# First expert of a gathered MLP kernel: partition sums by a product with ones, second matrix loaded by GpSimd, three x prepared ahead, the second sequence's first products in front

**Trace summary.** How to read it: one execution, slowest core, us unless ns; L and a number is a source line. 1 busy time by engine, 2 the same in 40 slices (tenths; PEclk the granted TensorE clock), 3 DMA queues, 4 the chain that set the end, 5 groups by cost and what they waited for, 6 DMA issues and landing times.

```text
span 2790.2 us, 54938 instructions
## 1 busy us (share of the span) xinstructions
PE 2679.8 (96%) x12306; PEld 1208.7 (43%) x12307; DVE 1959.2 (70%) x4919; ACT 930.0 (33%) x1689; POOL 1368.4 (49%) x1619
## 2 busy tenths in 40 slices
PE   2899999999999999999999999999999999999998
PEld 1344444444444444444444444444444444444443
DVE  4577677677777777777777777777766776777676
ACT  4333333333333333333333333333333333333332
POOL 4778717872017872577600577607872677500000
PEclk9899999999999999999999999999999999999999
DMA  4577556865446865658644658646776667444343
GB/s 159 143 135 191 128 134 152 182 150 118 85 94 158 179 147 129 147 126 193 151 84 93 148 126 194 149 83 166 169 150 120 166 126 175 113 92 89 83 98 65
DMA packets 742569, 376.01 MB, mean 135 GB/s; under 512 B 682816, under 2 KB 682944, under 8 KB 733824
## 3 DMA queue, kind: packets, MB, share of 16 engines
q1 hardware_dynamic: 677568, 173.95, 36.6%
q0 software_dynamic: 25984, 130.29, 14.7%
q10 hardware_dynamic: 38976, 71.32, 8.1%
HBM read 174.13 MB, written 33.55 MB: 74 GB/s over the span
## 4 chain that ended last, share of the span: by engine, by line
PE 79%; DMA 6%; DVE 5%; issue 4%; POOL 2%; DVEq 2%; ACT 1%; ACTq 0%; SPq 0%; POOLq 0%
PE o_ps L850 40%; PE z_ps L834 39%; DMA hT<-h 2%; DMA xT<-x 2%; DMA xbuf<-in_x 2%; DVE z_ps L647 1%; DVEq L196 1%; ACT z_ps L472 1%; DVE h L657 0%; ACT x L467 0%; DVE ln L674 0%; DVE y L702 0%; DVE r_ps L673 0%; ACTq L196 0%; POOL wo L340 0%
## 5 line engine op out<-in xcount | busy, mean ns | idle before, releaser
L850 PE MATMUL o_ps<-wo,hT 128*128 x6144 | 1419.7, 381 | 24.0 <-DMA hT<-h 15.7
L834 PE MATMUL z_ps<-wi,xT 128*128 x6096 | 1401.7, 380 | 31.0 <-DMA xT<-x 18.8
L850 PEld LDWEIGHTS o_ps<-wo,hT 128*128 128x128 f16 x6144 | 603.6, 98 | 758.2 <-issue 41.7
L834 PEld LDWEIGHTS z_ps<-wi,xT 128*128 128x128 f16 x6096 | 597.0, 98 | 759.6 <-issue 56.8
L472 ACT ACTIVATE z_ps<-z_ps 128x512 f32<-128x512 f32 x512 | 299.1, 584 | 1760.6 <-DVE z_ps L647 1746.2
L647 DVE SCALAR_TENSOR_TENSOR z_ps<-z_ps,tok,bi_all 128x512 f32<-128x512 f32 x512 | 387.4, 757 | 217.4 <-PE z_ps L834 156.8
L406 POOL TENSOR_TENSOR wi<-staged 128x512 f32<-128x512 f32 x112 | 117.7, 1051 | 646.6 <-DVE r_ps L667 635.5
L657 DVE SCALAR_TENSOR_TENSOR h<-z_ps,tok,h 128x512 f16<-128x512 f32 x512 | 380.2, 743 | 7.4 <-ACT h L478 6.9
L478 ACT ACTIVATE h<-z_ps,tok 128x512 f16<-128x512 f32 x512 | 351.8, 687 | 19.0
L652 DVE SCALAR_TENSOR_TENSOR x<-xbuf,tok,x 128x512 f16<-128x512 f16 (+1 forms) x128 | 121.1, 946 | 189.2 <-ACT x L467 189.2
L702 DVE SCALAR_TENSOR_TENSOR y<-r_ps,rot,y 128x128 f32<-128x128 f32 x512 | 195.2, 456 | 5.0 <-ACT y L485 2.0
(11 more groups left out here) (126 smaller groups left out, 1408.8 us busy)
## 6 DMA issues: line engine op xcount, KB each, us to landing
staged<-in_L_cond_Wi POOLq DMA_DIRECT2D x56, 1024.0 KB, 6.0
staged<-in_L_cond_Wo POOLq DMA_DIRECT2D x56, 1024.0 KB, 6.8
xbuf<-in_x ACTq DMA_DIRECT2D x128, 256.0 KB, 3.6
out<-y ACTq DMA_DIRECT2D x128, 256.0 KB, 3.5
hT<-h SPq DMA_TRANSPOSE x512, 4.2
bi_all<-in_L_cond_bi POOLq DMA_DIRECT2D x7, 1024.0 KB, 9.7
wi<-in_L_cond_Wi SPq DMA_DIRECT2D x4, 1024.0 KB, 8.7
wo<-in_L_cond_Wo ACTq DMA_DIRECT2D x4, 1024.0 KB, 11.4
```

The costliest lines, as they stand in the source:

```text
L834: last = t.matmul(z_ps[:, n, :], xT16[:, j, a, k, :], wi16[:, bass.ds(b, 1), w, k, cs], start=(k == 0 and (a, w) == PASSES[0]), stop=(k == ...
L850: last = t.matmul(o_ps[:, j, :], hT16[:, n, a, c, :], wo16[:, bass.ds(b, 1), w, n * GC + c, :], start=(n == 0 and c == 0 and (a, w) == PAS ...
```

**Timings so far.**

- device time, median of 3 runs: 2797.54 us (2796.03 to 2798.73)
- the profiled execution's own time: 2791.9 us
- its span in the profile: 2790.2 us
- TensorE busy: 2679.8 us (96%)
- VectorE / ScalarE / GpSimd busy: 1959.2 us (70%) / 930.0 us (33%) / 1368.4 us (49%)
- chain of work that ended last: PE 79%, DMA 6%, DVE 5%, issue 4%, POOL 2%
- mean rate of the DMA engines: 135 GB/s

**Task.**

```python
Wi_b, Wo_b = Wi[expert_idx], Wo[expert_idx]      # one expert for each sequence
h = gelu(einsum('bsh,bhi->bsi', x, Wi_b) + bi_b)   # exact gelu
r = einsum('bsi,bih->bsh', h, Wo_b) + bo_b + x
y = (r - mean(r)) * rsqrt(var(r) + 1e-12) * gamma_b + beta_b
out = rotate(y, theta_b, phi_b)                    # pairs of values turned by two angles per sequence
```

**Change tried.** It edits the preparation of the first expert and the first iterations; the loop's body stays.

- `boot_matrix`, `boot_bias`, GpSimd's squares and its split are gone. ScalarE squares all quarters of both matrices and the bias (`bias_squares`, in two halves). TensorE sums over the partitions by a product of a 128x128 matrix of ones with the four columns of sums (`column_sums`, into `r_ps`); VectorE adds the four columns and makes the scales with three operations of one column (`matrix_scale`, `bias_scale`).
- Wo is loaded from GpSimd's queue, when Wi's last quarter has landed; so are bo, gamma and beta. VectorE makes all low parts of Wo, with the low part of the third x between them.
- ScalarE takes the sines and loads the gelu table (through a gelu of one column, `spare`) ahead of the first square; VectorE's angle arithmetic moves in front of the tables.
- The x of sequences 1 and 2 get their high and low halves in the preparation, so `ahead` in iterations 0 and 1 is off.
- TensorE does all four first products of sequence 1 ahead of the second products of sequence 0 (`first_iteration`); since `hT16` has one buffer, SP's queue waits for each of these second products before it transposes the same group of sequence 1 (`s_bg2`).

```diff
@@ sync
-            load_bgb(sp, e0, 0, s_bbias)
...
                     for n in range(NB - 1):
+                        if not inner and s == 1:
+                            sp.wait_ge(s_bg2, n + 1)
                         transpose_h(n)
@@ gpsimd
-            acc0 = flat(wo16, 0).bitcast(F32)[:, Q * QN // 2:Q * QN // 2 + QN]
-            first_raw = flat(wi16, 1).bitcast(F32)[:, 0:QN]
-            pool.wait_ge(s_braw[0], 16)
-            chain.step(g.tensor_tensor(acc0, first_raw, first_raw, ALU.mult))
-            chain.step(g.tensor_copy(boot_ss[:, 0:1], fold(acc0)))
-            g.engine_nop().then_inc(s_bsqp, 1)
-            boot_matrix(0)
-            boot_bias()
-            boot_matrix(1)
-            for q in range(WO_SPLIT, Q):
...
-            pool.wait_ge(s_blo, Q + WO_SPLIT)
+            pool.wait_ge(s_tables, 1)
+            e0 = slot_value(pool, EXPERT, 0, E - 1)
+            raw = wo16[:, 1].rearrange("p a k n -> p (a k n)").bitcast(F32)
+            pool.wait_ge(s_braw[Q - 1], 16)
+            for q in range(Q):
+                pool.dma_start(by_rows(raw[:, q * QN:(q + 1) * QN]), wo_quarter(e0, q)).then_inc(s_braw[Q + q], 16)
+            load_bgb(pool, e0, 0, s_bbgb)
+            pool.wait_ge(s_blo, 2 * Q)
             g.engine_nop().then_inc(s_wo, 1)
@@ scalar
+            def bias_squares():
+                act.wait_ge(s_bbias, 16)
+                for h in range(2):
+                    chain.step(a.activation(drop[:, 0:I // 2], bi_all[:, 0, h * I // 2:(h + 1) * I // 2], ACT.Square,
+                                            accum_out=boot_ss[:, 2 * Q + 1 + h:2 * Q + 2 + h]))
+                a.nop().then_inc(s_bsqb, 1)
...
             act.wait_ge(s_tables, 1)
             load_x(0, 0, slot_value(act, BATCH, 0, S - 1))
+            act.wait_ge(s_ang, 1)
+            a.activation(angle[:, 20:24], angle[:, 16:20], ACT.Sin).then_inc(s_sin, 1)
+            a.activation(spare[:], angle[:, 16:17], ACT.Gelu)
+            squares(0, 0)
             act.wait_ge(s_tables, 2)
-            e0 = slot_value(act, EXPERT, 0, E - 1)
-            fetch_x(1, 1)
             sum_x(0, 0)
             squares(0, 1)
+            fetch_x(1, 1)
             hi_x(0)
             squares(0, 2)
             squares(0, 3)
             sum_x(1, 1)
-            for q in range(Q):
-                act.dma_start(by_rows(raws[1][:, q * QN:(q + 1) * QN]),
-                              wo_quarter(e0, q)).then_inc(s_braw[Q + q], 16)
-            act.wait_ge(s_ang, 1)
-            a.activation(angle[:, 20:24], angle[:, 16:20], ACT.Sin).then_inc(s_sin, 1)
             hi_parts(0)
+            bias_squares()
+            act.wait_ge(s_xT, 16)
+            hi_x(1)
             for q in range(Q):
                 squares(1, q)
             iteration(0, 0)
+            act.wait_ge(s_xT, 32)
+            hi_x(2)
             hi_parts(1)
@@ vector (iterations 0 and 1 no longer do scale_x and lo_x, iteration 1 not lo_group(0, 3))
+            def matrix_scale(m):
+                dve.wait_ge(s_bsum, m + 1)
+                total = boot_ss[:, 2 * Q:2 * Q + 1]
+                step(v.reduce_sum(total, r_ps[:, m * Q:(m + 1) * Q], AX.X))
+                exponent(total)
+                v.tensor_scalar(as_int(wscale[:, m:m + 1]), as_int(TM), float(-EXP1), float(SCALE * EXP1),
+                                ALU.mult, ALU.add).then_inc(s_bscale, 1)
...
             dve.wait_ge(s_sin, 1)
             for j in range(4):
                 step(v.tensor_copy(spread[:, j * P:(j + 1) * P], angle[:, 20 + j:21 + j].to_broadcast([P, P])))
             v.engine_nop().then_inc(s_onehot, 1)
+            scale_x(0)
+            lo_x(0)
...
+            matrix_scale(0)
+            scale_x(1)
+            lo_parts(0)
+            v.engine_nop().then_inc(s_wi, 1)
+            bias_scale()
+            lo_x(1)
             iteration(0, 0)
-            lo_parts(1)
+            lo_group(0, 0, NB - 1)
+            scale_x(2)
+            matrix_scale(1)
+            lo_parts(1, range(2))
+            lo_x(2)
+            lo_parts(1, range(2, Q))
+            dve.wait_ge(s_bbgb, 48)
@@ tensor
+            def first_iteration():
+                b, r = slot_value(pe, BUF, 1, 1), slot_value(pe, RANK, 1, E - 1)
+                pe.wait_ge(s_xT, 32)
+                pe.wait_ge(s_wi, r + 1)
+                for n in range(NB):
+                    first_product(1, 1, n, b)
+                for n in range(NB):
+                    pe.wait_ge(s_blo, Q + n + 1)
+                    last = second_product(0, 0, n, 0)
+                    if n < NB - 1:
+                        last.then_inc(s_bg2, 1)
+
+            def column_sums(m):
+                pe.wait_ge(s_bsq, (m + 1) * Q)
+                t.matmul(r_ps[:, m * Q:(m + 1) * Q], ones_m[:], boot_ss[:, m * Q:(m + 1) * Q],
+                         start=True, stop=True).then_inc(s_bsum, 1)
...
+            column_sums(0)
             pe.wait_ge(s_xT, 16)
             first_product_by_quarters()
-            pipeline(pe, iteration)
+            column_sums(1)
+            pipeline(pe, lambda s, k, inner=False: first_iteration() if not inner and s == 1 else iteration(s, k, inner))
```

More of the change, by code:

```diff
@@ L120, in expert_mlp_rotate_kernel @@
         pool_s = sb("pool_s", [P, 4])
-        boot_ss = sb("boot_ss", [P, 2 * Q + 2])
+        boot_ss = sb("boot_ss", [P, 2 * Q + 3])
+        ones_m = sb("ones_m", [P, P])
+        spare = sb("spare", [P, 1])
         z_ps = pb("z_ps", [P, NB, BANK])
@@ L281, in _ @@
                                    BOUND * EXP1)):
-                last = g.memset(consts[:, j:j + 1], c)
-            last.then_inc(s_iota, 1)
+                g.memset(consts[:, j:j + 1], c)
+            g.memset(ones_m[:], 1.0).then_inc(s_iota, 1)
             def scale_of(ss, scale_out, outs, chain):
@@ L303, in scales @@
                     scale_of(ss, None, [(col(NBI), 5)], chain)
[L306 to L324, removed]
             PIECE = 512
@@ L494, in iteration @@
             def iteration(s, k, inner=False):
-                ahead, here, last = there(s, 1, inner), there(s, 0, inner), there(s, -2, inner)
+                ahead, here, last = inner or 2 <= s < S - 1, there(s, 0, inner), there(s, -2, inner)
                 if ahead:
@@ L531, in squares @@
                 a.nop().then_inc(s_bsq, 1)
+            def bias_squares():
[4 more added lines that the diff above has]
+                a.nop().then_inc(s_bsqb, 1)
             def hi_parts(m):
-                act.wait_ge(s_bscale, (1, 3)[m])
-                for q in range((Q, WO_SPLIT)[m]):
+                act.wait_ge(s_bscale, m + 1)
+                for q in range(Q):
                     c = slice(q * QN, (q + 1) * QN)
@@ L588, in _ @@
             v.tensor_scalar(tab[0:1, BATCH:BATCH + 1], least[:, 1:2], S - 1, None, ALU.bitwise_and).then_inc(s_tables, 1)
+            dve.wait_ge(s_angin, 32)
+            turns, r = angle[:, 4:6], angle[:, 8:10]
+            step(v.tensor_scalar(turns, angle[:, 0:2], 1.0 / 6.283185307179586, TO_INTEGER, ALU.mult, ALU.add))
+            step(v.tensor_scalar(turns, turns, -TO_INTEGER, None, ALU.add))
+            step(v.tensor_copy(r, angle[:, 0:2]))
+            for part in TWO_PI_PARTS:
+                step(v.scalar_tensor_tensor(out=r, in0=turns, scalar=-part, in1=r, op0=ALU.mult, op1=ALU.add))
+            step(v.tensor_scalar(angle[:, 18:20], r, BELOW_PI, -BELOW_PI, ALU.min, ALU.max))
+            step(v.scalar_tensor_tensor(out=r, in0=angle[:, 18:20], scalar=-1.0, in1=angle[:, 18:20],
+                                        op0=ALU.mult, op1=ALU.max))
+            v.tensor_scalar(angle[:, 16:18], r, -1.0, 1.5707963267948966, ALU.mult, ALU.add).then_inc(s_ang, 1)
             pos, start, first, rank, fe = (cols[:, j:j + 1] for j in range(5))
@@ L708, in iteration @@
                 chain.clear()
-                ahead, here = there(s, 1, inner), there(s, 0, inner)
+                ahead, here = inner or 2 <= s < S - 1, there(s, 0, inner)
                 back, last = there(s, -1, inner), there(s, -2, inner)
@@ L724, in iteration @@
                     z_bank(s, 0, b)
-                if back:
+                if back and (inner or s > 1):
                     lo_group(s - 1, 1 - k, NB - 1)
@@ L761, in lo_parts @@
                                            in1=his[m][:, c], op0=ALU.mult, op1=ALU.subtract).then_inc(s_blo, 1)
[L762 to L777, removed]
-            v.tensor_scalar(angle[:, 16:18], r, -1.0, 1.5707963267948966, ALU.mult, ALU.add).then_inc(s_ang, 1)
-            total(0)
             dve.wait_ge(s_sin, 1)
@@ L854, in second_product @@
                     last.then_inc(s_g2, 1)
+                return last
             def iteration(s, k, inner=False):
                 back, here = there(s, -1, inner), there(s, 0, inner)
-                boot = not inner and s == 1
                 b = b1 = r1 = None
                 if back:
-                    b1 = slot_value(pe, BUF, s - 1, 1)
```

(7 more changed lines are left out.)

46 lines of the change are left out of this document (18 added, 28 removed).

**Outcome.**

| | before | after |
|---|---|---|
| median (lowest to highest), us | 2797.22 (2796.03 to 2798.73), 4 runs | 2765.7 (2754.53 to 2775.8), 4 runs |
| the profiled execution, its span | 2791.9, 2790.2 | 2766.84, 2765.0 |

A forecast was written before the change was run, and what follows sets the result against it. TensorE bounds the kernel, with 81.0 us lost at its start. Gain 81.0 - 51.5 - 1.0 = 28.5 us: profiled execution 2763.4, less its distance to the median 5.6 us, so median 2769.0; range 2758 to 2780.

The forecast's parts named there:

- One sign that the prediction had named as wrong: On ScalarE at the start: waiting for Wo at 37 to 45 us would show the prediction wrong.
- The agreement at 73.3: On VectorE: the second sequence's first h complete at 73.3 us, 4.3 us of it from register loads to low half.
- Rival 3: ScalarE's squares: Wo through GpSimd's queue comes late, each us behind 43.6 adding one; no gain 0.02, loss 0.04.
- the 1.7 us of register loads: On VectorE after Wo's last split: 1.7 us before the second sequence's h, an estimate from GpSimd.
- The 2.2 us of idle: On TensorE: idle from 71.1 to 73.3, until the second sequence's first h is complete.
- the lower bound of 2.43: On VectorE: a 2048-column split with GpSimd idle, taken as 2.45 us, bounds 2.43 and 2.99.
- The Trainium skill's rule cited there: VectorE operations with two SBUF inputs and GpSimd operations reading SBUF lock each other out; all 0.55 us per split goes.
- The transpose and the clock: Transposed h beside 2 MB of loads takes 9.4 us; TensorE's 6.8 us gap halves the clock, costing 2.5 us more.
- the 12.65 forecast: On TensorE: the second sequence's 48 first products take 12.65 us at the lower clock, 48.0 to 60.7.
- the 2.61 us at 161.33: TensorE gap from a transpose beside a staged load; even chance to come back, 1.0 to 1.3 us.
- the 81.0: TensorE's lost time at 161.33 before the change: 372 products done, 80.3 us of work, 81.0 us lost.
- the largest term: Scale of Wi: 6.67 and 8.25 us around GpSimd's partition sum go, scale at 26.0 instead of 42.4.

The follow-up runs named there:

- e3: Kernel after, with GpSimd waiting for the second sequence's third transposed group before loading the second expert: median 2757.6 us, ratio to before 0.9894.
- e10: Kernel after, with GpSimd again splitting the last two quarters of Wo instead of VectorE alone: median 2771.08 us, ratio to before 0.9942.
- e1: Kernel after, run again unedited for its spread: median 2758.47 us over 7 runs, ratio to before 0.9903.
- e7: e2 with Wi's sum over partitions by GpSimd's partition_all_reduce instead of the product with ones: median 2768.05 us, ratio to before 0.9921.
- e9: e7 with a one-column GpSimd product added right ahead of the partition sum and one right behind: 2788.83 us, one run.
- e6: e3 with first products of sequence 1 and second products of sequence 0 by turns again: median 2755.26 us, ratio to before 0.9883.
- e2: Kernel after, with Wo, bo, gamma and beta loaded from SP's queue instead of GpSimd's: median 2761.4 us, ratio to before 0.9899.
- e5: Kernel after, with GpSimd's DMA descriptor memory set to 4096 instead of 1024: median 2758.85 us, ratio to before 0.9895.
- e11: Kernel after with the edits of e3 and e5 together: median 2754.11 us, ratio to before 0.988.

**Why the prediction was right.**

| step | predicted | measured |
|---|---|---|
| high halves of Wi begin | 26.0 | 25.90 |
| first low half, first product | 30.5 | 30.51 |
| first gelu | 45.7 | 49.19 |
| Wo's high halves begin | 54.7 | 57.14 |
| Wo's low halves end | 67.3 | 69.06 |
| first products of sequence 1 begin | 48.0 | 51.55 |
| second products of sequence 0 end | 71.1 | 74 |
| first h of sequence 1 complete | 73.3 | 73.2 |
| transposed h there | 82.7 | 81.97 |
| lost by then, half clock with it | 51.5 | 50.1 |

**The path was right.** ScalarE's chain set the first gelu, VectorE's splits of Wo set the second sequence's h, and the stall went to that h's transpose beside 2 MB of staged loads, as e3 shows. One sign that the prediction had named as wrong came all the same: ScalarE waited 4.16 us for Wo, up to 47.07.

**The agreement at 73.3 is two errors that cancel.** The gelu was 3.5 us late because of Wo's loads; "issued when Wi has landed, at about 22 ... the worst landed after 14.4 ..., so by 38" took the landing of four loads issued together, and here they went out 6 to 7 us apart. Rival 3 had named that ("if the four loads came one after the other") and priced it from the slowest transfer; the last load in fact landed at 47.07, 3.5 us behind its 43.6. Against it stood three terms put too long: from the gelu to Wo's high halves 8.0 us instead of 9.0 (on ScalarE, whose sum of squares of the third x ended 6.5 us behind the gelu, not 7.5), the four splits with the low x 9.8 instead of 10.6, and from the last split to h 4.2 instead of 6.0 (both on VectorE). In the last the 1.7 us of register loads, guessed from GpSimd, were not found: VectorE's next operation started at once. The 2.2 us of idle ahead of the third sequence's first product did not come either: TensorE, itself 3 us late, was busy until 74.

**A split costs 2.29 us** (9.14 for four), less than the lower bound of 2.43, against 2.99 with GpSimd beside it. The Trainium skill's rule cited there agrees. e10 has both again: with GpSimd at work two splits of Wo took 5.26 us instead of 4.62, and a GpSimd operation of 0.69 us took 2.61.

**The transpose and the clock** were put a little high: 8.4 us instead of 9.4, a gap of 5.29 instead of 6.8, 1.8 us of slow products instead of 2.5. The account came out 1.4 us better than forecast. One row was misread on the way: the 0.84 beside the first sequence's 48 products is the mean of a stretch whose last 13.8 us were idle on TensorE. From 47 to 60, where they ran, the granted clock was 1.00, as it was from 30.5 to 43 after (12.44 us); why the first of them are slow all the same no run shows. The second sequence's products, for which the row was used, did run at 0.50, the lower level, until 54, behind 6 us without products, and took 12.18 us instead of the 12.65 forecast, so the term held.

**The steady part was where the sum was off.** Of the 2.61 us at 161.33, which stand in the 81.0 (and a second time in the 15.7 of the earlier trace rows), I let 1.0 come back, so 1.6 us should have been won behind f. Of the 28.2 us gained by f the profiled execution kept 25.2 of span, so 3.0 were lost there; e1, with nearly the same start, gained 29.2 by f and 36.1 of span, so 6.9 were won. The steady part's wait for x differs by 8.0 us between these two executions of one kernel, and the range had no term for that. So it is luck that the forecast lies only 3.3 us from a median of four runs that spread over 21; what the runs bear out is the account of the start, not the 1.0.

**The reason for the largest term was incomplete.** The prediction read the 6.67 and 8.25 us as belonging to the sum over partitions, to be saved by the product with ones. e7 shows that the product saves nothing where GpSimd has only the sum to do, and e9 that 18 us hang on the ordinary GpSimd operations next to it. What saved the 14.9 us of the kernel before is then that GpSimd no longer squares, folds and forms scales around the sum. By parts, at f: this about 15 us (18 in e9), Wo's halves away from GpSimd 7, the third x ahead and the new order about 0 as things stand, Wo through GpSimd's queue a loss of 2 to 5.5 (e2, e5), the meeting of staged loads and transposes a loss of 6. These are effects one at a time and need not add up to 28: the products in front are worth nothing because the transposes are late (e6). No run puts the bias back on GpSimd, or the sines and the gelu table behind the squares, so what these parts gave is not shown.

**What to carry to other kernels.**

Follow one engine's account (work done against the clock at a fixed instruction) when whole times spread more than the effect; here it resolved 1 us where whole times couldn't resolve 10 (e11). An idle time next to a costly instruction need not be that instruction's: put the instruction alone (e7), then its neighbours back (e9), before naming a price. And when a stage is pulled ahead, ask what the next stage's loads then meet: here the second expert's staged loads met the very transposes that TensorE was waiting for, and delaying them by one wait gained 6 us at the fixed instruction.

**What the runs showed of the hardware.**

- GpSimd lost 8.59 and 9.53 us between a 0.2 us tensor operation and a partition sum, in both directions (e9), and nothing ahead of the sum where it stood alone after idle time (e7). In the steady part of the kernel after it does the same, beside 647.0 us of waiting for VectorE: 14 idle times of 99.9 us in all and 14 of 83.8, 7.1 and 6.0 us each:

```profile
POOL pool_s L290 <- issue: 99.9, 14, 7.6
POOL pool_s L388 <- issue: 83.8, 14, 6.3
```

- Loads of 1 MB in rows of 2 KB, issued by GpSimd, went out 6 to 7 us apart with the descriptor memory set to 1024, and four in 3.21 us with 4096 (after, e5). Two of 1 MB in rows of 8 KB went out in 1.12 us at 1024 (after).
- A DMA transpose took 4.0 us without and 8.4 us with two 1 MB loads issued 2 to 3 us ahead of it (e3, after).
